# An attention and expert layer on one core: one maximum of the odd turn issued ahead of the even turn's value product, pieces moved to odd turns, and a later load

**Trace summary.** The page is one execution under the profiler, slowest core; times in us unless marked ns, Lnnn a source line. Parts: engine busy times, 40 slices in busy tenths (PEclk is TensorE's granted clock), DMA queues, the critical chain, the costliest instruction groups (busy, mean ns, idle before and its releaser), DMA issues.

```text
span 851.3 us, 14464 instructions
## 1 busy us (share of the span) xinstructions
PE 775.7 (91%) x4972; PEld 259.9 (31%) x4972; DVE 700.5 (82%) x1322; ACT 604.6 (71%) x792; POOL 389.4 (46%) x531
## 2 busy tenths in 40 slices
PE   7685699999999999989999999999999999999976
PEld 3231122222333233323333233323232333333324
DVE  3784488999989898989988998998999999999303
ACT  2321477776887787877877788877787878878861
POOL 5450534425465756444654747342424242424352
PEclk9765699999999999999999999999999999999997
DMA  4235101354230202354011102454201011011110
GB/s 107 34 53 78 39 14 21 46 75 76 39 65 15 65 1 59 50 87 73 27 40 39 40 4 64 50 94 59 46 8 37 17 31 24 26 28 26 34 38 14
DMA packets 49624, 37.18 MB, mean 44 GB/s; under 512 B 20632, under 2 KB 42912, under 8 KB 49552
## 3 DMA queue, kind: packets, MB, share of 16 engines
q1 hardware_dynamic: 48688, 35.87, 23.1%
q10 hardware_dynamic: 864, 0.39, 0.2%
HBM read 15.16 MB, written 2.40 MB: 21 GB/s over the span
## 4 chain that ended last, share of the span: by engine, by line
PE 73%; DVE 13%; issue 4%; ACT 4%; DMA 3%; SPq 2%; POOL 1%; ACTq 0%; DVEq 0%; POOLq 0%
PE ps_o L1161 25%; PE ps_m L1042 17%; PE ps_s L1126 13%; DVE mx L927 10%; PE ps_s L1109 8%; ACT prob L798 2%; DMA den<-o_sb 1%; DMA q_st<-ms_t 1%; PE ps_s L1084 1%; PE ps_s L1092 1%; PE ps_s L965 1%; PE ps_m L1169 1%; SPq L338 1%; PE ps_s L973 1%; ACT rc L766 1%
## 5 line engine op out<-in xcount | busy, mean ns | idle before, releaser
L927 DVE TENSOR_REDUCE mx<-ps_m 128x1 f32<-128x512 f32 x1024 | 638.5, 682 | 81.4 <-PE ps_m L1042 81.0
L798 ACT ACTIVATE prob<-ps_s 128x1024 f32<-128x1024 f32 x512 | 504.7, 1022 | 67.2 <-PE ps_s L1126 52.2
L1042 PE MATMUL ps_m<-k_st,q_st 48*128 48x512 bf16 x1024 | 255.7, 393 | 29.7 <-DVE mx L927 27.6
L1161 PE MATMUL ps_o<-prob,v_ring 128*32 128x512 f32 x2048 | 273.6, 606 | 0.1
L1126 PE MATMUL ps_s<-q_st,k_st 51*128 51x512 bf16 x1024 | 224.2, 386 | 23.8 <-DMA q_st<-ms_t 17.9
L1042 PEld LDWEIGHTS ps_m<-k_st,q_st 48*128 48x128 bf16 x1024 | 73.2, 94 | 325.2 <-DVE mx L927 282.3
L646 POOL TENSOR_TENSOR zm<-z_t,oh_bc 128x1024 f32<-128x1024 f32 x30 | 86.3, 2902 | 19.2 <-DMA oh_bc<-max_rows 19.2
L1109 PE MATMUL ps_s<-ew_t,zm 128*128 128x128 f32 x480 | 86.5, 306 | 4.0 <-POOL zm L646 4.0
L654 POOL TENSOR_TENSOR x<-x,e_sb 128x256 f32<-128x256 f32 x45 | 32.8, 729 | 114.0 <-ACT e_sb L784 111.7
L784 ACT ACTIVATE e_sb<-ps_s 128x128 f32<-128x128 f32 x120 | 33.3, 278 | 72.0 <-PE ps_s L1109 70.5
L1126 PEld LDWEIGHTS ps_s<-q_st,k_st 51*128 51x128 bf16 x1024 | 51.0, 93 | 83.0 <-issue 30.1
(11 more groups left out here) (129 smaller groups left out, 486.2 us busy)
## 6 DMA issues: line engine op xcount, KB each, us to landing
oh_bc<-max_rows SPq DMA_DIRECT2D x15, 512.0 KB, 3.9
q_st<-split_sb SPq DMA_DIRECT2D x96, 64.0 KB
k_st<-split_sb SPq DMA_DIRECT2D x48, 128.0 KB
rc<-rc SPq DMA_DIRECT2D x48, 64.0 KB, 2.0
xres<-in_L_attn_x SPq DMA_DIRECT2D x32, 64.0 KB, 2.3
out<-x SPq DMA_DIRECT2D x31, 64.0 KB, 2.2
a_raw<-o_sb SPq DMA_DIRECT2D x60, 32.0 KB
a_rden<-rden_t SPq DMA_DIRECT2D x15, 128.0 KB
```

What stands on the lines that cost most here:

```text
L798: nc.scalar.activation(prob[:, s % SLOTS, :, :].rearrange("p a q -> p (a q)"), src[:, :], ACT.Exp, scale=SCALE).then_inc(s_sfree, 1)
L927: nc.vector.tensor_reduce(mx[:, hq % 2, j, a, tile, half_k:half_k + 1], src[:, :], AX.X, ALU.max).then_inc(s_mfree, 1)
L1042: mm(to[:, :], q_st[rows, par, half, 2 * hg + a, tile * P:(tile + 1) * P], k_st[rows, par, 2 * hg + a, half_k * HALF:(half_k + 1) * HALF], ...
L1161: ins = mm(ps_o[i * CG:(i + 1) * CG, :], v_ring[:, g % 2, tile, i, :], prob[:, (v + i // 2) % SLOTS, i % 2, :], start=tile == 0, stop=tile ...
```

**Starting point.**

| | before |
|---|---|
| median of 3 runs | 855.29 us |
| profiled execution | 853.14 us |
| its span | 851.3 us |
| mean granted TensorE clock | 0.956 |
| busy: PE, DVE, ACT, POOL | 775.7, 700.5, 604.6, 389.4 us |
| chain that ended last | PE 73%, DVE 13%, issue 4%, ACT 4%, DMA 3%, SPq 2% |

**Task.**

```python
def attn(x):                      # on layernorm(x)
    q, k, v = split(x @ qkv_w.T + qkv_b)
    q = q * cos + rotate_half(q) * sin
    k = k * cos + rotate_half(k) * sin
    p = softmax(einsum('abhqd,abhkd->abhqk', q, k) * 8 ** -0.5)
    return einsum('abhqk,bhkd->abhqd', p, v).reshape(B, N, D) @ proj_w.T + proj_b
x = x + attn(layernorm(x))
z = layernorm(x)
chosen = argmax(einsum('bsh,eh->bse', z, gate_w))
out = x + z + einsum('bsef,bse->bsf', einsum('bsh,efh->bsef', z, expert_w), onehot(chosen))
```

**Patch.** The max tile (t+1, j = 1) of each odd turn is issued at the end of the even turn t, after the scores of that turn and before its lump; the two scores of a turn are issued in the order j = 1, 0. Pieces of the batches get other turns, mostly odd ones. Batch 2's load of x goes from turn 8 to turn 32 (-120 to -96 in `turn_of`). The ones of the second stack are placed from ScalarE's queue at turn 13 and no longer from SyncE's at turn 10. In the prologue, the weights come before the rotary tables, these are made in halves, the first queries and keys are made one by one, GpSimd starts on the late half after the low parts of the first half, and ScalarE runs one Exp on a 128x1 tile.

```diff
-T_VALUES0, T_EXPERTS0, T_TAIL0 = (3, 5, 7, 9), (13, 15), 17
-T_FIRST_K1, T_FIRST_Q1 = 5, 11
+T_VALUES0, T_EXPERTS0, T_TAIL0 = (3, 5, 7, 9), (15, 17), 18
+T_LATE_HIGH, T_LATE_MIDDLE = (3, 9), (4, 11)
+T_FIRST_K1, T_FIRST_Q1 = 6, 13
...
-    turns = {"load": (-120,), "stats": (-32, -31, -30, -29), "root": (-27,), "xn": (-25, -13), "xt": (-19, -11, 1, 7),
-             "qk": (-3, 13, 25, 55), "turned": (-2, 14, 26, 56), "rope": (2, 19, 39, 61), "split": (8, 28, 51, 71), "v": (45, 53, 57, 61), "stack": (76,)}
-    early = {("load", 0): 0, ("stats", 0): 2, ("stats", 1): 3, ("stats", 2): 4, ("stats", 3): 5, ("root", 0): 9, ("xn", 0): 10, ("xn", 1): 13,
-             ("xt", 0): 15, ("xt", 1): 16, ("xt", 2): 18, ("xt", 3): 20, ("qk", 0): 19, ("turned", 0): 19, ("qk", 1): 21, ("turned", 1): 21,
-             ("rope", 0): 23, ("split", 0): 26, ("rope", 1): 29, ("split", 1): 35, ("qk", 2): 37, ("turned", 2): 38}
+    turns = {"load": (-96,), "stats": (-44, -38, -30, -22), "root": (-15,), "xn": (-13, -10), "xt": (-7, -5, 25, 27),
+             "qk": (-3, 13, 29, 45), "turned": (-2, 14, 30, 46), "rope": (7, 19, 51, 71), "split": (22, 39, 54, 83), "v": (57, 59, 61, 77), "stack": (87,)}
+    early = {("load", 0): 0, ("stats", 0): 4, ("stats", 1): 5, ("stats", 2): 7, ("stats", 3): 8, ("root", 0): 17, ("xn", 0): 18, ("xn", 1): 21,
+             ("xt", 0): 23, ("xt", 1): 25, ("xt", 2): 29, ("xt", 3): 31, ("qk", 0): 27, ("turned", 0): 28, ("qk", 1): 33, ("turned", 1): 34,
+             ("rope", 0): 33, ("split", 0): 36, ("rope", 1): 39, ("split", 1): 42, ("qk", 2): 43, ("turned", 2): 44, ("rope", 2): 49, ("split", 2): 53, ("qk", 3): 55, ("turned", 3): 56}
...
-                if t == T_FIRST_K1 + 5:
-                    sp.wait_ge(s_mfree, M_AT["first k", 1, 1] + 1)
-                    place_ones(sp, 1)
...
-            pool.wait_ge(s_sfree, S_AT["table", 1] + 1)
+            pool.wait_ge(s_sfree, S_AT["table", 1, 1] + 1)
+            pool.wait_ge(s_lo0, 2)
...
+            nc.scalar.activation(warm[:, :], sign[:, :], ACT.Exp)
...
                 if t == T_FIRST_Q1:
                     first_q(1)
+                    act.wait_ge(s_mfree, M_AT["first k", 1, 1] + 1)
+                    place_ones(act, 1)
...
             for t in range(END):
                 if t < UNITS:
-                    for j in (1, 0):
-                        max_of(t, j)
...
+                    if t % 2 == 0:
+                        max_of(t, 1)
+                    max_of(t, 0)
...
                     to = fill_s("scores", s)
-                    for j in range(PAIR):
+                    for j in (1, 0):
...
+                if t % 2 == 0 and t + 1 < UNITS:
+                    max_of(t + 1, 1)
                 if t == L_SPREAD:
...
                 v = t - T_PV
                 if 0 <= v < UNITS and v % 2 == 0:
...
```

More of the change, by code:

```diff
@@ L94, in score_ring @@
 def score_ring():
+    yield "weights",
     for n in range(2):
-        yield "table", n
-    yield "weights",
+        yield "table", n, 0
     yield "xt", 0, 0
     yield "xt", 0, 1
-    for qk in (1, 0):
-        yield "late qk", qk
-    yield "first q", 0
+    yield "late qk", 1
+    for n in range(2):
+        yield "table", n, 1
+    yield "late qk", 0
+    for a in range(2):
+        yield "first q", 0, a
     for t in range(END):
         if t == T_FIRST_Q1:
-            yield "first q", 1
+            for a in range(2):
+                yield "first q", 1, a
         for n in range(4):
@@ L217, in layer_kernel @@
         sign = sb("sign", [P, 1])
+        warm = sb("warm", [P, 1])
         zeros = sb("zeros", [P, PAIR, 2, UT])
@@ L680, in v_copy @@
                 nc.scalar.activation(v_nat[:, b % 2, 2 * n:2 * n + 2, :].rearrange("p t d -> p (t d)"), src[:, 0:2 * P], ACT.Copy).then_inc(s_sfree, 1)
[L682 to L685, removed]
             src = filled_with("weights")
@@ L688, in _, with table_half @@
             nc.scalar.activation(b_qk[:, :, :].rearrange("p a b -> p (a b)"), src[:, 5 * P:5 * P + 4], ACT.Copy).then_inc(s_sfree, 1)
+            def table_half(half):
+                for n, table in enumerate((cos_t, sin_t)):
+                    src = filled_with("table", n, half)
+                    nc.scalar.activation(table[:, half * HALF:(half + 1) * HALF].rearrange("p (c r) -> p c r", r=BLOCK), src[:, 0:HALF].rearrange("p (r c) -> p c r", r=BLOCK),
+                                         ACT.Copy, scale=sign[:, 0:1] if n else 1.0).then_inc(s_sfree, 1)
+            table_half(0)
             xt_copy(0, 0, UT)
@@ L705, in first_q @@
             def first_q(f):
-                src = filled_with("first q", f)
-                nc.scalar.activation(q_st[:, 1, f, 0:2, :], src[:, :].rearrange("p (a n) -> p a n", a=2), ACT.Copy).then_inc(s_sfree, 1)
+                for a in range(2):
+                    src = filled_with("first q", f, a)
+                    nc.scalar.activation(q_st[:, 1, f, a, :], src[:, 0:HALF], ACT.Copy).then_inc(s_sfree, 1)
             high_first(0, 1)
@@ L713, in _ @@
             middle_first(1, 0)
+            table_half(1)
             late_qk(0)
@@ L731, in _ @@
                 for n, qk in enumerate((1, 0)):
-                    if t == (1, 6)[n]:
+                    if t == T_LATE_HIGH[n]:
                         act.wait_ge(s_rope1, n + 1)
                         nc.scalar.activation(split_sb[:, qk, 0, HALF:N], rc1[:, qk, 0, :], ACT.Copy).then_inc(s_hi1, 1)
-                    if t == (2, 8)[n]:
+                    if t == T_LATE_MIDDLE[n]:
                         act.wait_ge(s_res1, n + 1)
@@ L966, in values @@
                 ins.then_inc(s_sfull, 1)
[L968 to L974, removed]
             pe.wait_ge(s_wqkv, 32)
@@ L983, in _, with table_half @@
             ins.then_inc(s_sfull, 1)
+            def table_half(half):
+                for n in range(2):
+                    to = fill_s("table", n, half)
+                    mm(to[:, 0:HALF], sel, tables[:, n, :].rearrange("p (r c) -> p r c", c=GROUPS_C)[:, :, half * GROUPS_C // 2:(half + 1) * GROUPS_C // 2], start=True, stop=True).then_inc(s_sfull, 1)
+            pe.wait_ge(s_sel, 1)
+            pe.wait_ge(s_tables, 32)
+            table_half(0)
             tokens_t(0, 0, UT)
@@ L1004, in picked, with first_k, first_q @@
                 return ins
-            def first_k(f):
-                for a in range(2):
[L1008 to L1018, removed]
+            def first_k(f, a):
+                picked(fill_m("first k", f, a)[:, :], 1, a, f).then_inc(s_mfull, 1)
+            def first_q(f, a):
+                picked(fill_s("first q", f, a)[:, 0:HALF], 0, a, f).then_inc(s_sfull, 1)
+            for qk in (1, 0):
+                for a in range(2):
+                    project(fill_m("qk", qk, a)[:, :], qk, a, 0).then_inc(s_mfull, 1)
             late_qk(1)
-            project(fill_m("qk", 0, 1)[:, :], 0, 1, 0).then_inc(s_mfull, 1)
+            table_half(1)
             late_qk(0)
             pe.wait_ge(s_pick, 2)
[L1023 to L1026, removed]
+            for a in range(2):
+                first_k(0, a)
+                first_q(0, a)
             def max_of(t, j):
@@ L1036, in max_of @@
                     pe.wait_ge(s_stack[par], 16 * LOADS * (b // 2 + 1))
+                if t < 2 and j == 1:
+                    pe.wait_ge(s_mfree, M_AT["first k", 0, t] + 1)
+                    pe.wait_ge(s_sfree, S_AT["first q", 0, t] + 1)
                 if t == TURNS // 2 and j == 1:
@@ L1039, in max_of @@
                 if t == TURNS and j == 1:
-                    pe.wait_ge(s_sfree, S_AT["first q", 1] + 1)
+                    pe.wait_ge(s_sfree, S_AT["first q", 1, 1] + 1)
                 to = fill_m("max", t, j)
@@ L1046, in _ @@
                 if t < UNITS:
-                    for j in (1, 0):
-                        max_of(t, j)
[L1050 to L1053, removed]
+                    if t % 2 == 0:
+                        max_of(t, 1)
+                    max_of(t, 0)
+                for a in range(2):
+                    if t == T_FIRST_K1:
+                        first_k(1, a)
+                    if t == T_FIRST_Q1:
+                        first_q(1, a)
                 for n in range(4):
@@ L1127, in _ @@
                                  q_st[rows, stack_of(g), half, 2 * hg + a, :], start=True, stop=True)
-                        if j == 1:
+                        if j == 0:
                             ins.then_inc(s_sfull, 1)
+                if t % 2 == 0 and t + 1 < UNITS:
+                    max_of(t + 1, 1)
                 if t == L_SPREAD:
```

**Outcome.** Slower: a run takes 4.0% more time than it did.

The changed kernel takes 888.65 us in the median (887.0 to 890.79, four runs) against 856.06 us before on the same chip: a ratio of 1.0395, 95% interval [1.0342, 1.0448]. It is 33 us slower; 814 us were forecast.

A forecast was written before the change was run, and what follows sets the result against it. The prediction took a stall in the fill and the TensorE-VectorE hand-over in every pair of turns to bound the kernel: 855.3 - 13 - 28 is 814 us, range 796 to 838.

The forecast's parts named there:

- 13 us off: Fill, 76 to 93 us: closing SyncE's 18 us issue gap was to save 13 of the 17 us of standstill.
- Those moved out of the fill come back later: Pieces: those moved to odd turns help, those moved out of the fill return later; no size given.
- 28 us from VectorE's waits in the pair of turns: Pair of turns: one maximum ahead of the lump fills three banks, saving 28 of VectorE's 49.5 us waiting for TensorE.
- the table halves and early loads: Table halves and early loads: counted as nothing in the forecast time.
- The strongest way to slower: TensorE limits; bank waits hold lump and scores 0.2 us; 256 pairs lose 51 us against 13 gained: 893 us; slower 0.06.

**Why the prediction was wrong.**

**The main cause of the loss is the order of SyncE's transfers; the order of the maxima comes second.** Three stalls, one at each change of batch, cost 37.9 us, against 13.9 us won in the fill (the first turns, until all engines have work). The change starts the next batch's 36 stack transfers, which bring its queries and keys into place, at turn 87 and no longer at 76. Then its 128 KB key transfers are in flight when the small store of the inverted sums goes out at turn 96; the store lands 9.9 us later (within 4.4 us before the change), SyncE waits for it, and the row of maxima that the scores need stands behind that wait. With nothing changed but the order of these transfers (the 64 KB query transfers first) the kernel took 863.33 us, 25.3 us less. The prediction had no term for this. It read the in-order queue in the fill and took 13 us off for it, and didn't ask what the same queue would meet in the other batches, where the diff moved 36 transfers by 11 turns. "Those moved out of the fill come back later" named pieces, with no price and no place.

**The step that was argued and failed: 28 us from VectorE's waits in the pair of turns.** The prediction said that VectorE starves behind the lump (the value product of an even turn), and that one maximum ahead of the lump would win 28 of its 49.5 us of waiting; TensorE as the true limit it left to its case for slower. In pairs without a piece (a projection, an expert product or other work of TensorE put at one of their turns) the step held: from 2.80 us with the old order to 2.57, where VectorE's four maxima take 2.50, and VectorE's wait there is gone. But only 10.3 of the 49.5 us lay in such pairs. In pairs with a piece, five of six, TensorE sets the pace: the chain of such a pair has no wait in it, with lump, piece and matmuls one behind the other. There it matters that two matmuls on the two halves of the partitions run at the same time, 0.32 us for two behind the lump and 0.32 for one. One maximum ahead of the lump breaks that pair of matmuls up, and the piece keeps the other from finding a partner: 0.21 us more. In the mean such a pair of turns takes 3.00 us and with the old order 2.87. Weighted, 0.84 x 0.13 - 0.16 x 0.23 is 0.07 us a pair, 19 us in 256 pairs. With the order alone undone the kernel took 869.76 us, 18.9 us less: the order is a loss of 19 us, where the order and the moved pieces together were to gain 28. The pieces gave some 6 us; in the trace the stretches between the stalls lose 10.4 us.

Of the 75 us between the forecast and the measured time this term thus makes 38 and the stalls another 38; the fill gave 1 us more than forecast.

That the lone matmul is the reason is read from the chains of the two kernels, entry by entry, and agrees with the medians of the pairs with a piece (2.93 and 2.72 us); no run isolates it. Two that tried to keep the matmuls paired by moving the maximum or the pieces took 904.42 and 940.15 us, because VectorE or ScalarE came into the chain; putting the scores alone back in the old order took 892.45 us, no difference that can be told.

**What held: the fill, in part by luck.** 13 us were taken off for the stall there, and turn 32 starts 13.9 us earlier. But the stall gave only 9.1 us: the two turns from 24 on take 10.2 us, before 19.3. Another 5.5 us had been won by turn 24, ahead of the stall, by parts of the fill for which the prediction had no gain (it counted the table halves and early loads as nothing); no run separates them. The kernel before with the later load alone took 843.65 us against 855.53, ratio 0.9872 [0.9832, 0.9912], 11.9 us less: that the one wait on SyncE made most of the stall is shown.

**The strongest way to slower came near in time for another reason.** It gave 893 us, with TensorE as the true limit and a maximum that waits 0.2 us for a bank ahead of each lump. TensorE is the limit in the pairs with a piece; but the chain of such a pair shows no wait for a bank, the 0.21 us there is the maximum's own slot, and the stalls took twice what the order took, 37.9 against 18.9 us.

**What stays open.** After the reordering of the transfers 13.8 us of the stalls remain: 7.1 us of the same wait for the row, and the half clock for 10.2 and 6.8 us behind two of the three waits. Whether an earlier start of the stack would remove them wasn't tried: the last split of the batch is at turn 83 now, and the transfers wait for it. Nor was the reordering run together with the old order of the maxima. The moved pieces taken alone are worth some 6 us of gain in the stretches between the stalls, worked out from the run with the old order and not run by themselves.

**What to carry to other kernels.**

When pieces move, follow every transfer that moves with them along the in-order queue to the next wait of that queue, in every batch and not only where the stall of today is. Before an instruction is moved, look whether it runs together with a neighbour: an entry "x2" of the chain that takes as long as an entry of one is a pair, and taking half of it away saves nothing. Before a wait is counted as something to win, sort it by turns with and without extra work. And test whether a gain from an earlier buffer holds in the turns that carry extra work, when these are most of the turns.

**What the runs showed of the hardware.**

A 16 KB store issued among SBUF-to-SBUF transfers of 128 KB landed after 9.9 us (the changed kernel), among those of 64 KB within 4.4 us (the kernel before), on the same queue.

A stall of TensorE cost more than itself. With the stall of 9.1 us in the changed kernel, in a step of 12.5 us, the granted clock was 0.50, the lower of its two levels, for 13.6 us from 194.9 us on, the first 6 of them still in the stall. With the queries first, an idle time of 1.1 us at the same turn left it at 1.00, and those of 2.4 and 3.6 us one and two batches later were followed by 10.2 and 6.8 us at 0.50; these two steps were 7.0 and 5.6 us long.

The first maximum behind the lump, or the first scores behind a piece, take 0.32 us in the chain, and maxima or scores behind one another 0.22. The Trainium skill (TensorEngine Tiling (Array Packing), "Key Properties") says that a change of the tiling mode drains the engine; the 0.10 us here agree with that, though no run separates it from the start of a matmul.
